# Last products with tokens on partitions, turned gate and sum, and new instruction lists in a two-layer kernel

## The edit

The output product swaps its operands: y is the stationary operand and the projection the moving one, so that the result has tokens on partitions. The mean of squares is made in the same way, eight equal columns per block of 128 tokens. The gate and the sum `x + xn * g` are transposed on TensorE (`c_turn`), and `c_end` is one operation per block with the factor as a scalar per partition. The transposes and the ScalarE copy behind `c_end` are gone. The merge lists of all engines are new; of the 24 `warm` steps of TensorE's list two stand at its very end, and the first step runs two `warm` products in place of three.

```diff
-out_T = pf[:, 0:TOK]
-y_r = sqr
+m_rows_g = pf[:, 0:TOK]
+g_rows = norms[:, 0, :]
+y_r = sqr[:, 0:NB * 2 * SSW].rearrange("p (b k) -> p b k", b=NB)      # SSW = 8
 # TensorE
+def c_turn(k):
+    name, of, ready, used = (
+        ("gate_rows", gate_c, (S["c_silu"], NB), (S["gate_rows"], 1)),
+        ("sum_rows", c_sum, (S["c_sum"], 1), (S["out_rows"], NB)))[k]
+    pe.wait_ge(*ready)
+    wait_free(take_bank(name, used))
+    t, full = bank_to_fill(name)
+    for i in range(NT):
+        m = pe.transpose(t[:, i * D:i * D + D], of[:, i * 128:i * 128 + 128], ident)
+    m.then_inc(full, 1)
 def c_squares(bb):
...
-    for j in range(2):
-        m = mm(t[:, 0:SEQ], wt("mean"), ysq[:, j, bb, :], start=(j == 0), stop=(j == 1))
+    for i in range(2):
+        for j in range(2):
+            m = mm(t[:, i * SSW:i * SSW + SSW], ysq[:, j, bb, i * 128:i * 128 + 128], wt("mean")[:, 0:SSW],
+                   start=(j == 0), stop=(j == 1))
 def c_out(b):
...
-    for j in range(2):
-        m = mm(kept_bank(2 + b)[:, 0:SEQ], outp[:, j, :], ym[:, j, b, :], start=(j == 0), stop=(j == 1))
+    for i in range(2):
+        for j in range(2):
+            m = mm(kept_bank(2 + b)[:, i * D:i * D + D], ym[:, j, b, i * 128:i * 128 + 128], outp[:, j, :],
+                   start=(j == 0), stop=(j == 1))
-def c_end(b):      # TensorE: two transposes; ScalarE: a copy of 256 columns
 # ScalarE
+def c_turn(k):
+    if k == 0:
+        act.wait_ge(*bank_filled("gate_rows"))
+        A(g_rows, bank_to_read("gate_rows")[:, :], ACT.Identity).then_inc(S["gate_rows"], 1)
 def c_rstd(b):     # Ln and Exp
-    ... y_r[:, tokens(b)], t[:, 0:SEQ]
+    ... y_r[:, b, :], t[:, 0:2 * SSW]
 # VectorE
+def c_gated(b):
+    dve.wait_ge(S["gate_rows"], 1)
+    dve.wait_ge(S["m_out"], b + 1)
+    TT(m_rows_g[:, tokens(b)], kept_bank(2 + b)[:, 0:SEQ], g_rows[:, tokens(b)], ALU.mult)
 def c_end(b):
-    TT(mine, kept_bank(2 + b)[:, 0:SEQ], y_r[:, tokens(b)], ALU.mult)
-    TT(mine, mine, gate_c[:, tokens(b)], ALU.mult)
-    TT(mine, mine, c_sum[:, tokens(b)], ALU.add)
+    for i in range(2):
+        mine = slice((2 * b + i) * D, (2 * b + i) * D + D)
+        m = STT(out=out_rows[:, 2 * b + i, :], in0=m_rows_g[:, mine], scalar=y_r[:, b, i * SSW:i * SSW + 1],
+                in1=t[:, mine], op0=ALU.mult, op1=ALU.add)
 # TensorE's list from the second layer on
-dt expert expert dt conv conv conv_bc expert expert decay expert decay z mix rows mix decay decay
-expert expert expert state x4 mix x6 state x4 squares out squares out end end
+dt expert expert dt conv conv conv_bc z rows decay decay mix mix expert x5 decay decay expert
+state x4 mix x6 state x4 turn out squares out turn squares warm warm weights
 # ScalarE's
-... conv_bc expert expert expert z rows expert expert expert squares gate squares rstd rstd end end
+... conv_bc z rows expert x6 gate squares squares turn turn rstd rstd
 # VectorE's
-... weight decay mix decay mix y mix mix mix mix weight x5 y gate end end
+... weight decay mix decay mix y y gate gated gated end end weight weight weight
 # all lists: other interleavings of 0, 1, a and warm in the first 155 us
```

More of the change, by code:

```diff
@@ L114 @@
     "g_negmax g_exp g_sum g_rsum gates expert mixed mixed_pe shares out_stored conv conv_weights conv_silu weights_dve "
-    "weights_pool y_squared y_rstd c_silu c_mixed_in c_sum m_out out_T out_rows a_wo "
+    "weights_pool y_squared y_rstd c_silu c_mixed_in c_sum m_out gate_rows m_gated out_rows a_wo "
 ).split()
@@ L148 @@
     ("c_expert", 7), ("c_state", 4), ("c_squares", 0), ("c_state", 5), ("c_mix", 7), ("c_state", 6), ("c_rstd", 0),
-    ("c_state", 7), ("c_y", 1), ("c_out", 0), ("c_gate",), ("c_squares", 1), ("c_out", 1), ("c_rstd", 1),
-    ("c_end", 0), ("c_end", 1),
+    ("c_state", 7), ("c_y", 1), ("c_gate",), ("c_out", 0), ("c_turn", 0), ("c_squares", 1),
+    ("c_out", 1), ("c_turn", 1), ("c_gated", 0), ("c_gated", 1), ("c_rstd", 1), ("c_end", 0), ("c_end", 1),
 ]
 NWARM = 24
+SSW = 8
 MERGE = {
     "pe": (
[3 rows of a table removed]
-        "0 warm warm 0 warm 1 1 dt expert expert dt conv conv conv_bc expert expert decay expert decay z mix rows "
-        "mix decay decay expert expert expert state state state state mix mix mix mix mix mix state state state "
-        "state squares out squares out end end"
[3 rows of a table added]
+        "1 0 0 1 1 dt expert expert dt conv conv conv_bc z rows decay decay mix mix expert expert expert expert "
+        "expert decay decay expert state state state state mix mix mix mix mix mix state state state state turn "
+        "out squares out turn squares warm warm weights"
@@ L165 @@
     ),
     "act": (
[L167 to L170, removed]
+        "0 a 0 1 1 a 0 1 1 1 0 1 1 0 1 1 0 0 1 0 1 0 1 0 1 1 0 0 0 0 a 1 1 a 1 1 0 0 a 1 1 0 1 a 0 1 0 0 1 a 0 0 "
@@ L171 @@
+        "1 1 0 1 0 1 0 1 0 1 0 1 1 1 a 0 0 a 1 weights 0 0 0 a a a 1 0 0 a a 1 0 0 a 0 a 1 1 0 0 1 1 expert "
+        "expert dt dt diag diag diag diag conv_bc z rows expert expert expert expert expert expert gate squares "
+        "squares turn turn rstd rstd"
     ),
     "dve": (
-        "0 0 1 1 0 1 1 a 1 0 a 1 0 a 1 1 0 1 0 1 0 0 0 1 a 0 1 1 a 0 1 0 a 1 0 1 a a 1 0 1 0 a 1 1 a 0 1 a 0 1 0 "
-        "0 a 1 0 0 1 a weights 1 0 1 0 1 0 1 0 1 0 0 1 1 a 0 1 a 0 1 0 a 0 a 0 1 a 0 1 a 0 0 0 1 1 0 0 1 1 dt dt "
@@ L175 @@
-        "conv conv diag diag diag diag conv_bc decay decay mix mix rows weight weight weight decay mix decay mix "
-        "y mix mix mix mix weight weight weight weight weight y gate end end"
+        "0 0 1 1 0 1 1 a 1 0 a 1 0 a 1 1 0 1 0 1 0 1 a 1 0 0 a 1 0 1 0 0 a 0 1 1 a a 1 0 1 a 0 1 1 a 0 1 a 0 1 0 "
+        "0 1 a a 0 0 1 0 1 1 0 1 0 1 0 1 0 1 1 0 1 a 0 0 1 0 a a 0 a 1 a 0 0 1 a 0 0 0 1 1 0 0 1 1 dt weights dt "
+        "conv conv diag diag diag diag conv_bc mix rows mix decay decay weight weight weight weight mix mix mix "
@@ L177 @@
+        "mix weight decay mix decay mix y y gate gated gated end end weight weight weight"
     ),
     "pool": (
-        "0 1 1 0 1 1 0 0 1 1 1 1 0 0 0 1 1 1 0 0 0 0 1 1 1 1 0 0 weights 0 0 1 1 1 1 0 0 1 1 1 0 0 0 0 0 diag "
-        "diag diag diag mix mix weight mix mix mix mix mix mix weight weight weight weight weight weight weight"
+        "0 0 1 1 1 1 0 0 1 1 1 1 0 0 1 1 1 0 0 0 0 0 1 1 1 1 0 0 0 0 weights 1 1 1 1 0 0 1 1 1 0 0 0 0 0 diag "
+        "diag diag diag mix mix mix mix mix mix mix mix weight weight weight weight weight weight weight weight"
@@ L181 @@
     ),
     "sp": (
-        "0 0 1 1 1 0 1 1 0 0 a 1 1 1 1 0 0 1 0 0 0 a end end"
+        "0 0 1 1 0 1 1 1 0 0 a 1 1 1 1 0 0 0 0 1 0 a end end"
     ),
@@ L192, in streams @@
     for step in C_STEPS:
-        named.setdefault(step[0][2:], []).append(step)
+        named.setdefault(step[0][2:] + (str(step[1]) if step[0][:2] == "t_" else ""), []).append(step)
     return named
@@ L468, in first_x @@
                 pe.wait_ge(consts, WARM_CONSTS)
-                warm(3, VA[:, :, :].rearrange("p t v -> p (t v)")[:, 0:TOK], WORK[NBANK - 1])
+                warm(2, VA[:, :, :].rearrange("p t v -> p (t v)")[:, 0:TOK], WORK[NBANK - 1])
                 pe.wait_ge(weights("ident"), 16)
@@ L933, in c_out @@
                 pe.wait_ge(S["y_gated"], b + 1)
-                for j in range(2):
-                    m = mm(kept_bank(2 + b)[:, 0:SEQ], outp[:, j, :], ym[:, j, b, :], start=(j == 0), stop=(j == 1))
+                for i in range(2):
+                    for j in range(2):
+                        m = mm(kept_bank(2 + b)[:, i * D:i * D + D], ym[:, j, b, i * 128:i * 128 + 128], outp[:, j, :],
+                               start=(j == 0), stop=(j == 1))
                 m.then_inc(S["m_out"], 1)
-            def c_end(b):
[L940 to L945, removed]
             steps = {
@@ L952, in _ @@
                 "c_decay": c_decay, "c_state": c_state, "c_expert": c_expert,
-                "c_squares": c_squares, "c_out": c_out, "c_end": c_end, "c_mix": c_mix,
+                "c_squares": c_squares, "c_out": c_out, "c_mix": c_mix, "c_turn": c_turn,
             }
@@ L1226, in c_rstd @@
                 t = bank_to_read(("m_ss", b))
-                A(y_r[:, tokens(b)], t[:, 0:SEQ], ACT.Ln, bias=EPS, scale=0.5).then_inc(S["y_rstd"], 1)
+                A(y_r[:, b, :], t[:, 0:2 * SSW], ACT.Ln, bias=EPS, scale=0.5).then_inc(S["y_rstd"], 1)
                 act.wait_ge(S["y_rstd"], 2 * b + 1)
[L1229 to L1236, removed]
+                A(y_r[:, b, :], y_r[:, b, :], ACT.Exp, scale=-0.5).then_inc(S["y_rstd"], 1)
             steps = {
@@ L1242, in _ @@
                 "c_conv_bc": c_conv_bc, "c_z": c_z, "c_rows": c_rows, "c_expert": c_expert, "c_gate": c_gate,
-                "c_squares": c_squares, "c_rstd": c_rstd, "c_diag": c_diag, "c_end": c_end,
+                "c_squares": c_squares, "c_rstd": c_rstd, "c_diag": c_diag, "c_turn": c_turn,
             }
@@ L1616, in c_gate @@
```

(17 more changed lines are left out.)

## What the kernel has to compute

```python
x = x + attention(norm(x)) * silu(local_blocks(norm(x)))       # first layer
xn = layernorm(x)
# second layer, branch s: a state space product
y = y * silu(z)
y = y * rsqrt(mean(y * y, axis=-1) + 1e-05) * norm_w           # mean over 256 channels
s = xn + y @ out_proj_w.T
# second layer, branch g: a mixture of eight experts
g = silu(sum_e gates[b, e] * gelu(xn @ expert_w[e].T + expert_b[e]))
out = x + s * g                                                # (16, 256, 128), float32
```

## The kernel as it stood

| | |
|---|---|
| time, median of 3 | 196.03 us (195.85 to 196.35) |
| the profiled execution's own time | 195.85 us |
| its span, slowest core | 194.1 us (cores 192.1 to 194.1) |
| TensorE busy | 181.3 us, 93% |
| VectorE busy | 140.4 us, 72% |
| ScalarE busy | 123.5 us, 64% |
| GpSimd busy | 52.2 us, 27% |
| granted TensorE clock | 0.994 to 1.0 of full speed on all cores |

### One profiled run, no edit

The page is one execution under the profiler, slowest core; times in us unless marked ns, Lnnn a source line. Parts: engine busy times, 40 slices in busy tenths (PEclk is TensorE's granted clock), DMA queues, the critical chain, the costliest instruction groups (busy, mean ns, idle before and its releaser), DMA issues.

```text
span 194.1 us, 3924 instructions; the slowest of 8 cores (192.1 to 194.1 us)
## 1 busy us (share of the span) xinstructions
PE 181.3 (93%) x1376; PEld 118.7 (61%) x1376; DVE 140.4 (72%) x406; ACT 123.5 (64%) x294; POOL 52.2 (27%) x56
## 2 busy tenths in 40 slices
PE   6999999989999999999988989999997999999981
PEld 3684555667776767675636867665775554364750
DVE  2567899886878877979797765345755379889882
ACT  2317652799712884853849998546776374976681
POOL 2003644335500000527542544000000004519300
PEclk9999999999999999999999999999999999999999
DMA  6863223159950001113402000000000000000001
GB/s 137 246 216 152 92 84 110 22 124 270 312 202 7 0 0 43 70 76 140 139 27 61 2 2 3 3 0 3 0 0 0 0 0 0 0 5 2 2 0 54
DMA packets 5155, 12.64 MB, mean 65 GB/s; under 512 B 880, under 2 KB 1424, under 8 KB 4880
## 3 DMA queue, kind: packets, MB, share of 16 engines
q1 hardware_dynamic: 5136, 12.39, 20.8%
HBM read 6.85 MB, written 0.26 MB: 37 GB/s over the span
## 4 chain that ended last, share of the span: by engine, by line
PE 72%; DVE 9%; ACT 8%; DMA 4%; issue 2%; SPq 1%; POOL 1%; DVEq 0%; ACTq 0%
PE banks L647 6%; PE banks L724 5%; PE banks L505 4%; PE banks L559 4%; PE banks L909 4%; PE banks L506 4%; PE banks L844 4%; PE banks L700 3%; DVE MS L1344 3%; PE banks L576 3%; PE banks L739 3%; DMA W<-w 3%; PE banks L544 3%; PE banks L655 3%; PE banks L620 3%; PE banks L483 3%
## 5 line engine op out<-in xcount | busy, mean ns | idle before, releaser
L1664 POOL TENSOR_TENSOR QK<-QK,swapped 128x512 f32<-128x512 f32 x16 | 20.2, 1274 | 56.1 <-DMA swapped<-sines 56.1
L1059 ACT ACTIVATE MS<-MS,fnm 128x128 f32<-128x128 f32 x64 | 24.7, 391 | 5.0 <-DVE fnm L1344 5.0
L1690 POOL TENSOR_TENSOR MS<-MS,frs 128x512 f32<-128x512 f32 x16 | 16.6, 1041 | 23.8 <-DVE frs L1350 23.6
L1344 DVE CUSTOM_DVE_ANT_0 MS<-banks,W,qn 128x128 f32<-128x128 f32 x64 | 18.4, 345 | 5.2 <-PE banks L559 3.6
L1126 ACT ACTIVATE PT<-banks 128x1024 f32<-128x1024 f32 x16 | 15.5, 1021 | 7.4 <-PE banks L724 7.4
L1428 DVE TENSOR_REDUCE nmax<-banks 128x4 f32<-128x1024 f32 x16 | 18.8, 1219 | 1.8 <-PE banks L700 1.7
L1025 ACT ACTIVATE squares<-banks 128x512 f32<-128x512 f32 x16 | 9.6, 600 | 13.8 <-DVE sines L1313 13.7
L1312 DVE TENSOR_TENSOR QK<-banks,rope 128x512 f32<-128x512 f32 x16 | 11.0, 685 | 5.1 <-PE banks L506 3.4
L1700 POOL TENSOR_TENSOR QK<-W,dt 128x512 f32<-128x512 f32 x3 | 3.1, 1051 | 42.0 <-ACT dt L1170 42.0
L483 PE MATMUL banks<-W 128*128 128x256 f32 x48 | 12.3, 386 | 0.1
L1059 ACT ACTIVATION_READ_ACCUMULATOR MS<-MS,fnm 128x1 f32 x64 | 12.2, 191 | 0.0
(11 more groups left out here) (220 smaller groups left out, 408.2 us busy)
## 6 DMA issues: line engine op xcount, KB each, us to landing
swapped<-sines SPq DMA_DIRECT2D x32, 128.0 KB, 2.1
W<-w SPq DMA_DIRECT2D x1, 1562.0 KB, 16.0
W<-w SPq DMA_DIRECT2D x1, 1561.5 KB, 12.3
V<-V SPq DMA_DIRECT2D x8, 128.0 KB, 2.2
W<-w SPq DMA_DIRECT2D x1, 793.5 KB, 9.0
W<-w SPq DMA_DIRECT2D x1, 642.5 KB, 9.7
W<-w SPq DMA_DIRECT2D x1, 528.0 KB, 8.6
W<-w SPq DMA_DIRECT2D x2, 256.0 KB, 6.8
```

The lines of the kernel that those rows point to most:

```text
L1059: m = A(P, P, ACT.Exp, scale=-1.0, bias=pair_rows(fnm, b, s)[:, i:i + 1], accum_out=pair_rows(fsum, b, s)[:, i:i + 1])
L1344: dve.tensor_tensor_reduce(pair(MS, b, s)[:, c], t[:, a:a + 128], wt("band")[:, i % 2 * 128:i % 2 * 128 + 128], qn[:, 2 * b + i % 2, h:h + ...
L1664: gp.tensor_tensor(QK[:, p, :, tokens(b)], QK[:, p, :, tokens(b)], swapped[:, b, k % NSIN, :, :], ALU.add)\
L1690: gp.tensor_tensor(P, P, pair_rows(frs, b, s - 1).unsqueeze(2).to_broadcast([128, 4, 128]), ALU.mult)\
```

## Measured

Slower: a run takes 10.2% more time than it did.

| | before | after |
|---|---|---|
| time, median | 196.11 us (195.85 to 196.35) | 216.79 us (215.48 to 217.16) |
| ratio | | 1.1017, 95% interval [1.0963, 1.1071] |
| profiled execution, time and span | 195.85, 194.1 us | 215.48, 213.7 us |
| TensorE busy on the slowest core | 181.3 us | 204.4 us |

The kernel became 10% slower.

The account below looks back on a forecast made before the run. TensorE, 93% busy, was taken to bound the kernel up to the last state product, then a serial tail. Tail gain 1.2 us, warm products perhaps 0.6, reordering about a microsecond either way: 194.2 us, from 192.7 to 195.8.

Parts of the forecast that it names:

- The other reordering of 155 us: New instruction order in the first 155 us: could go either way by about a microsecond.
- The strongest way to the other side: First 155 us: TensorE waits some 2.5 us more, small products take longer; ends at 197 us; slower had chance 0.11.
- The three warm products fewer: Three TensorE warm products removed ahead of the tail; those before ready work give back perhaps 0.6 us.
- The tail: Serial chain from the second y's gating at 186.3 us to the end: about 2.1 us saved, 1.2 us net gain.
- The mean: Last mean in the tail: ready at about 189.3 us, not 188.1, after sum, four transposes and second squares.
- the factor: Factor in the tail, behind the last mean: ready at 189.8 us.
- the last sum: End of the tail's two last operations, put at 190.4 us.
- The second squares: In the tail, after the transposes of the sum: 0.9 us where 1.13 stood.
- Ln and Exp on 16 columns: In the tail: from 256 columns at 0.42 to 16 at about 0.22 us, saving 0.4 us.
- the two last operations: Operations of 128 columns at the tail's end: some 0.3 us each, ending at 190.4 us.
- the four transposes: TensorE transposes of the sum, ready at 187.6 us, ahead of the second squares: an estimated 0.9 us.
- a stage bound by TensorE: The second layer, claimed to stay bound by TensorE.

## Afterwards

### Why the prediction was wrong

The prediction was 194.2 us, 1.8 us faster; measured were 216.8 us, 10% slower.

**The main cause.** The granted clock of TensorE falls to 0.81 of full speed at about 12 us, on one or more pairs of neighbouring cores in every execution of the changed kernel, and stays there for about 159 us. Two things came together for it. One is TensorE's new list: three warm products (products of weights with themselves, whose result nobody reads), two projection steps and then seven such products in a row at 10.7 us, where the list before had five and went on with projections. Counted side by side on one chip, the kernel before fell in 1 of 44 pairs and the changed one in 12 of 28. The other is the data of those first ten products. With these ten made of zeros (all zeros as stationary operand, an identity moving) and everything else unchanged, no pair of 24 fell and the kernel took 194.57 us; with the ten on weights and the other fourteen on zeros 11 of 24 pairs fell and it took 216.4 us. (On a third chip the kernel before fell in 8 of 28 pairs too, so the new list makes a fall likelier and is not its only way.) A fallen core needs 213 to 215 us in place of 190 to 194 us, since TensorE bounds the first 155 us and nearly all its work there slows, and one fallen pair among four sets the metric.

The Trainium skill, page "TensorE: Matmul & The Clock Gate", Part 1, tells of a peak-current limiter that takes TensorE to 13/16 of its clock, holds it there while the load lasts, and is not tripped by operands of zeros. The level (0.81), the long hold (12 to 171 us) and the zeros agree with these runs; that it takes a whole die does not, since pairs fell here.

**The step that failed.** "The other reordering of 155 us can go either way by about a microsecond." That counted only waits and order at a fixed clock. The granted clock stood at 0.994 and more on all cores before, and the prediction took it as given for the new list, though the diff gathers ten data-carrying products in the first 14 us of a stream that had TensorE busy with hardly a gap. On a fallen core the second layer's first product starts at 173.8 us, where it started at 151.1 to 153.0 us before: the term that was put at about 1 us either way is 21 us. The strongest way to the other side, which the prediction put at 197 us, was more TensorE waiting; it did not name the clock.

**The three warm products fewer.** They were to give back 0.6 us, priced as products of 256 columns; the one taken from the first step has 512, and three such products took 4.3 to 5.3 us there where two take 3.6 to 3.8. On the cores that do not fall, taking them away did two opposite things. Where TensorE keeps its full clock, the second layer starts at 150.5 to 151.2 us and the core ends at 190.3 to 191.0 us in the profiled executions, about 1 us of that gained in the first 155 us. But on other cores TensorE works at the rate of 1.2 GHz for a while, at one of two places or at both, and each costs about 1.7 us.

The first place is the start. The missing third product of the first step leaves TensorE idle for 0.3 to 1.0 us near 6 us, and on three of the eight profiled cores it is at full clock only after 10 us: six records of warm products take 2.59 us on core 0, the rate of 1.2 GHz, where 1.46 us are the full clock's.

```profile
8.06 2.59 PE L485 MATMUL banks<-W 128*128 128x256 f32 x6
```

With the third product put back, every unfallen core ended between 190.4 and 191.2 us.

The second place is the norm ahead of the second layer. There the list before had three warm products between the small products of the norm, and the new list has none. Core 4 of the kernel before:

```profile
146.65 1.03 PE L483 MATMUL banks<-W 128*128 128x256 f32 x4
...
147.95 0.59 PE L483 MATMUL banks<-W 128*128 128x256 f32 x2
```

and core 4 of the changed kernel, timeline and stretch:

```profile
147.65 1.22 PE L800 MATMUL banks<-sqr,W 128*128 128x256 f32 x2 [1.10 <-ACT sqr L1152]
148.66 3.94 PE L466 MATMUL banks<-W 128*128 128x512 f32 x6
```

```profile
148.00:150.00 2.00, 2.00 (x4) 1.16 (x4) 0.25 (x2) 1.04 (x3) 0.00 (x0) 0.50 0.00 0
```

TensorE is idle for 0.71 and 1.10 us there in place of 0.89 us once, the granted clock goes to 0.50 (1.2 GHz), and six records that take 2.74 us on the other cores take 3.94 us. This core was at full clock early and 1.5 to 1.9 us ahead of the late ones, and still ended with them, at 192.3 us. Over all profiled executions the dip came to 10 of 38 unfallen cores with the new list ahead of the second layer and to none of 20 with the old one; putting only these three products back was not tried. The slowest core sets the metric, so in an execution without a fall it shows the loss and not the gain: the second layer begins at 152.3 to 152.7 us on the slow unfallen cores, against 153.0 us on the slowest core before, and only about 0.3 us is left of the first 155 us.

**The tail.** It was to gain 1.2 us, and did: from the end of the second y's gating to the end of the span 6.6 us, against 7.8 us before, on a core that kept its clock. The inner steps were right too. The mean was forecast 3.0 us behind the gating (its terms, 187.6 + 0.9 + 0.9, add up to 3.1) and came at 2.8 (188.38 - 185.54), the factor at 3.5 and came at 3.4, the last sum at 4.1 and came at 4.1. The second squares took 0.96 us (forecast 0.9), Ln and Exp on 16 columns 0.27 and 0.21 us, the two last operations 0.61 us together; the four transposes took 0.65 us in place of 0.9. From the second layer's first product to the gated y nothing changed, 33.3 us each (152.97 to 186.29 us before, 152.29 to 185.54 us after), as the prediction had it for a stage bound by TensorE.

**The sum without the fall.** The changed kernel with all 24 warm products on zeros took 194.45 us, ratio 0.992, and the forecast was 194.2 us. The tail's term held. That the rest came so near is in part luck: the 0.6 us for the warm products came out as a gain of about 1 us on some cores and a loss of about 1.7 us against it on others, and the slowest core happens to show a small gain. What moved the metric by 22 us was the clock.

**What stays open.** Whether it is the number of early warm products or the seven in a row was not separated: on a chip on which the kernel before fell in 8 of 28 pairs, the changed kernel with the seven moved away still fell in 7 of 16. Why chips differ so much was not tried. Nor was the part that the pair plays. Of the profiled pairs only those fell in which both cores had full clock when the early warm products began, though not all of these did; core 4 of the changed kernel ran the same seven products from 10.7 us at full clock, just as the fallen core 2 did, and kept it, with a late neighbour. So the late start of some cores may have spared their pair.

### What to carry to other kernels

That nobody reads a warm product does not make it free of effect. Make warm products of zeros; here that alone was worth 22 us on a 195 us kernel. Before taking one away, look at what TensorE waits for around it: idle time of 1.1 us was followed on some cores by a stretch at half clock that cost 1.7 us. Before comparing two kernels on all cores look at the granted clock of every core in every execution, and compare spans of cores at equal clock: here those showed the gain of the new tail that the median hid. A forecast for a kernel whose TensorE is over 90% busy needs a clause on the clock, with its price: about 21 us per 160 us at 0.81.

### What the runs showed of the hardware

- The fall came to pairs of neighbouring cores and never to one core alone, in every execution counted above; to one to four of the four pairs, on either die.
- The lower level is 0.81 of full speed, neither 1.2 nor 2.4 GHz. It began between 11.5 and 14.6 us in all profiles and was over between 171 and 175 us, behind the idle stretches around the second layer's norm (TensorE busy 9.24 of 11 us on one core). On some fallen cores the clock first went on down to 0.50 there, from about 168 to 173 us. A single idle stretch of 1.21 us at 97 us did not end it.
- The same kernel falls at very different rates on different chips: the kernel before in 8 of 28 pairs on one, in 1 of 44 and 1 of 40 on two others.
- Products of zeros kept the full clock up as those of weights do: 1.46 us for six records, clock 1.00, on core 1 with zeros in the first ten.
- Small moving operands cost their weight loads: four products with 8 columns took 0.96 us in eight records, with their weight loads busy for 0.97 us, and that is not much less than 1.13 us for two products with 256 columns.
